# Node update 1, the second router and its routing as one stage, with a row region per expert

**Profile.** The page is one execution under the profiler, slowest core; times in us unless marked ns, Lnnn a source line. Parts: engine busy times, 40 slices in busy tenths (PEclk is TensorE's granted clock), DMA queues, the critical chain, the costliest instruction groups (busy, mean ns, idle before and its releaser), DMA issues. The chain is left out here.

```text
span 2395.4 us, 30292 instructions
## 1 busy us (share of the span) xinstructions
PE 1949.1 (81%) x5986; PEld 1013.9 (42%) x5987; DVE 1118.2 (47%) x2307; ACT 705.7 (29%) x1250; POOL 1075.6 (45%) x1183
## 2 busy tenths in 40 slices
PE   1999999998839996959999999997888841299960
PEld 1333333333716664433333333332666631166640
DVE  5232232322700002847888888886443383044433
ACT  1333333333512221413333333333122141022210
POOL 1777777776130002626766676673000045411126
PEclk9655555555869998979999999998999955599985
DMA  4333333333633331858999999996210051221114
GB/s 130 103 101 102 101 101 102 102 102 93 254 119 106 105 105 55 318 188 247 264 262 262 263 255 267 263 264 186 60 22 9 0 193 51 81 67 62 64 53 143
DMA packets 152070, 336.97 MB, mean 141 GB/s; under 512 B 27625, under 2 KB 62675, under 8 KB 151627
## 3 DMA queue, kind: packets, MB, share of 16 engines
q0 software_dynamic: 64288, 194.84, 27.7%
q1 hardware_dynamic: 87372, 140.85, 19.1%
q10 hardware_dynamic: 351, 0.64, 0.1%
HBM read 264.08 MB, written 52.48 MB: 132 GB/s over the span
## 5 line engine op out<-in xcount | busy, mean ns | idle before, releaser
L516 PE MATMUL banks<-SCR 128*128 128x257 f32 x832 | 495.8, 706 | 46.5 <-ACT SCR L481 33.0
L1099 POOL DMA_INDIRECT SCR<-src_proj,src_items x416 | 398.6, 958 | 216.9 <-DVE SCR L1157 94.2
L470 POOL DMA_INDIRECT SCR<-h_rows,src_items x416 | 409.5, 984 | 172.9 <-ACT SCR L481 75.8
L1180 PE MATMUL banks<-SCR 128*128 128x512 f32 x832 | 388.5, 610 | 17.4 <-DVE SCR L1144 14.7
L516 PEld LDWEIGHTS banks<-SCR 128*128 128x128 f32 x832 | 205.7, 307 | 336.1 <-ACT SCR L481 336.1
L1129 ACT ACTIVATE SCR<-SCR 128x1024 f32<-128x1024 f32 x208 | 220.0, 1058 | 367.8 <-DVE SCR L1157 367.8
L481 ACT ACTIVATE SCR<-SCR,w_items 128x256 f32<-128x256 f32 x416 | 211.6, 509 | 328.9 <-DMA SCR<-h_rows,src_items 327.6
L1157 DVE TENSOR_TENSOR SCR<-SCR,banks 128x1024 f32<-128x1024 f32 x208 | 253.7, 1220 | 14.3 <-PE banks L1180 3.9
L1180 PEld LDWEIGHTS banks<-SCR 128*128 128x128 f32 x832 | 150.9, 191 | 252.7 <-issue 168.9
L506 DVE TENSOR_TENSOR BIG<-BIG,banks 64x257 f32 x208 | 87.5, 421 | 363.6 <-PE banks L516 360.4
L1191 PE MATMUL banks<-SCR,zeros 128*64 128x512 f32 x832 | 201.4, 605 | 0.0
(11 more groups left out here) (273 smaller groups left out, 2308.9 us busy)
## 6 DMA issues: line engine op xcount, KB each, us to landing
BIG<-in_L_ffn_w SPq DMA_DIRECT2D x16, 1024.0 KB, 8.9
SCR<-in_attr_t SPq DMA_DIRECT2D x104, 128.0 KB, 4.0
XTRA<-in_dst_row SPq DMA_DIRECT2D x104, 128.0 KB, 4.5
SCR<-dst_proj SPq DMA_DIRECT2D x104, 128.0 KB, 5.3
BIG<-zeros SPq DMA_DIRECT2D x25, 512.0 KB, 3.7
expert_in<-zeros SPq DMA_DIRECT2D x22, 512.0 KB, 6.2
BIG<-in_L_ffn_W SPq DMA_DIRECT2D x16, 512.0 KB, 9.9
BIG<-expert_in SPq DMA_DIRECT2D x56, 128.0 KB, 2.0
```

The costliest lines, as they stand in the source:

```text
L470: nc.gpsimd.indirect_dma_start(out=rows0[:, n % R0, :], out_offset=None, in_=H0, in_offset=bass.IndirectOffsetOnAxis(ap=src_items[:, n:n + ...
L516: mm = nc.tensor.matmul(BANKS[slot][:, 0:257], S0[:, slot, t * P:(t + 1) * P], msg0[:, (slot * TPG + t) % NMSG, :], start=t == 0, stop=t = ...
L1099: nc.gpsimd.indirect_dma_start(out=f_rows[:, n % R1, :], out_offset=None, in_=PROJ, in_offset=bass.IndirectOffsetOnAxis(ap=src_items[:, n: ...
L1180: mm = nc.tensor.matmul(BANKS[t], f_cat[:, slot, t * P:(t + 1) * P], f_rhs[:, slot, :], start=True, stop=True)
```

**Starting point.**

| what | before |
|---|---|
| median of three runs | 2397.13 us |
| profiled execution | 2397.14 us, span 2395.4 us |
| TensorE busy | 1949.1 us, 81% |
| VectorE busy | 1118.2 us, 47% |
| GpSimd busy | 1075.6 us, 45% |
| ScalarE busy | 705.7 us, 29% |
| moved by DMA | 336.97 MB, mean 141 GB/s |

**Reference program.**

```python
# layer 3: messages over edges, then the node update
m   = relu(concat[h[src], h[dst], edge_attr] @ eW1 + eb1) @ eW2 + eb2
agg = segment_sum(m, dst)
x   = x + layer_norm(h + (relu(concat[h, agg] @ nW1 + nb1) @ nW2 + nb2), ln_gamma, ln_beta)   # h = layernorm(x)
# layer 4: 8 experts, each node goes to its best 2
xn  = layer_norm(layernorm(x), gamma, beta)
w   = softmax(top_k(xn @ Wr + br, 2))
x   = x + sum over the two of  w * (gelu(xn @ W1[e] + b1[e]) @ W2[e] + b2[e])
```

**Modification.** The three Blocks become one, `update1`. The 25 tiles are split in a lone first tile and six groups of four. While TensorE does the matmuls of one group, the other engines take the layernorms, router logits and ranks of the group behind it, and GpSimd scatters the rows of a group as soon as their places are known. To know a place before all nodes are counted, each expert owns a region of 3,328 rows of BUF1 (REG) and the places inside count up through PREV and TOTAL; BUF1 and Y1 grow from 7,168 to 27,520 rows (ROWS1). `experts1` takes the first row of each of its 56 tiles from a table. Y1 is cleared as well, since its places are no longer all written. The clears of BUF0 and BUF1 move to setup (62 DMAs of at most 512 KB); that of Y1 (54) takes their place in node update 0 (22 before). The two layernorms of the router are folded to one pass. The projection stores the transposed rows in DRAM (HTD), from which the update reads them instead of normalizing and transposing; its sums come in by DMA. The experts' weights are loaded during the update instead of in the router.

```diff
 T1 = (2 * NODES - E) // P + E
-TRASH1 = T1 * P
+REG = -(-(NODES + P) // P) * P
+SPARE = T1 - -(-2 * NODES // P)
+ROWS1 = E * REG + SPARE * P
...
+HTD = dram("h1_transposed", (NPAD, D))
+BUF1 = dram("expert_in1", (ROWS1 + 2 * P, D))
+Y1 = dram("expert_out1", (ROWS1, D))
...
+sp.wait_ge(a_zero, 1)
+for buf, rows in ((BUF0, TRASH0), (BUF1, ROWS1)):
+    flat = buf[0:rows, :].rearrange("(p r) d -> p (r d)", p=P)
+    width = flat.shape[1]
+    for a in range(0, width, 1024):
+        sp.dma_start(flat[:, a:min(a + 1024, width)], zeros[:, 0:min(1024, width - a)]).then_inc(zero_fill, 16)
...
+def every_tile(eng, *stages):
+    for s in range(-max(lead for _, lead in stages), NT):
+        for step, lead in stages:
+            if 0 <= s + lead < NT:
+                step(s + lead, (s + lead) % 4, (s + lead) // 4)
...
+flat = Y1.rearrange("(p r) d -> p (r d)", p=P)
+width = flat.shape[1]
+for a in range(0, width, 1024):
+    sp.dma_start(flat[:, a:min(a + 1024, width)], zeros[:, 0:min(1024, width - a)]).then_inc(y_zero, 16)
...
 sp.dma_start(PROJ[ds(n * P, P), :], pstage[:, slot, :]).then_inc(e_store[slot], 16)
+hold(sp, e_xt, n + 3)
+sp.dma_start(HTD[ds(n * P, P), :], xt3[:, slot, :]).then_inc(e_store[slot], 16)
...
-hold(sp, e_store[slot], 32 * (use + 1))
+hold(sp, e_store[slot], 48 * (use + 1))
...
 hold(act, e_T, n + 5)
 hold(act, e_pq, 2 * n + 2)
+hold(act, e_landed, n + 1)
 nc.scalar.activation(xt3[:, slot, :], BANKS[slot % 2][:, 0:D], ACT.Copy).then_inc(e_xt, 1)
...
+def sums_a(n):
+    if n >= len(SUM_A):
+        sp.wait_ge(g_T, n - len(SUM_A) + 1)
+    to = SUM_A[n % len(SUM_A)]
+    sp.dma_start(to[0:WIN, :], acc1[0:WIN, 2 * n, :]).then_inc(a_in, 16)
+    sp.dma_start(to[WIN:P, :], acc1[WIN:P, 2 * n + 1, :]).then_inc(a_in, 16)
+def sums_b(n):
+    sp.wait_ge(v_fold, n)
+    sp.dma_start(SUM_B[0:WIN, :], acc1[WIN:P, 2 * n, :]).then_inc(b_in, 16)
+    sp.dma_start(SUM_B[WIN:P, :], acc1[0:WIN, 2 * n + 1, :]).then_inc(b_in, 16)
+    if n >= 2 and n % 2 == 0 and n <= 2 * E:
+        expert_weights(n // 2 - 1)
+    if n == 20:
+        sp.dma_start(b1r, io["L1_ffn_b1"].rearrange("e h -> (e h)").partition_broadcast(P).rearrange("p (e h) -> p e h", e=E)).then_inc(h_big, 16)
+    if n == 22:
+        sp.dma_start(b2r, io["L1_ffn_b2"].rearrange("e h -> (e h)").partition_broadcast(P).rearrange("p (e h) -> p e h", e=E)).then_inc(h_big, 16)
+def expert_weights(e):
+    sp.dma_start(W1s[:, e, :].rearrange("p (c h) -> p c h", c=2), io["L1_ffn_W1"][e, :, :].rearrange("(c p) h -> p c h", p=P)).then_inc(h_big, 16)
+    sp.dma_start(W2s[:, e, :].rearrange("p (f n) -> p f n", n=D), io["L1_ffn_W2"][e, :, :].rearrange("(f p) n -> p f n", p=P)).then_inc(h_big, 16)
...
+TILES = [[0]] + [list(range(a, a + 4)) for a in range(1, NT, 4)]
...
+        def rank(g):
+            w = len(TILES[g]) * E
+            pe.wait_ge(v_mem, g + 1)
+            nc.tensor.matmul(BANKS[5][:, 0:w], upto[:], MEM.rearrange("p t e -> p (t e)")[:, 0:w], start=True, stop=False)
+            nc.tensor.matmul(BANKS[5][:, 0:w], ones[:], PREV.rearrange("p t e -> p (t e)")[:, 0:w], start=False, stop=True).then_inc(g_rank, 1)
...
+        for g, tiles in enumerate(TILES):
+            w = len(tiles) * P
+            ahead = TILES[g + 1] if g < LAST else []
+            behind = TILES[g - 1] if g else []
+            pe.wait_ge(s_at, end_of(g))
+            pe.wait_ge(v_diag, g + 1)
+            if g:
+                pe.wait_ge(s_xt, first_of(g - 1))
+            for i in range(2):
+                for c in range(4):
+                    nc.tensor.matmul(BANKS[i][:, 0:w], eW2s[:, c, i * P:(i + 1) * P], AT[:, c, 0:w], start=c == 0, stop=False)
+                nc.tensor.matmul(BANKS[i][:, 0:w], eb2s[:, i * P:(i + 1) * P], diag[:, 0:w], start=False, stop=True).then_inc(g_agg, 1)
+                if i == 0 and g > 1:
+                    rank(g - 2)
+            if g == 0:
+                pe.wait_ge(v_w, 48)
+            pe.wait_ge(s_gt, 2 * g + 2)
+            pe.wait_ge(ht_in, 16 * end_of(g))
+            for f in range(4):
+                if 4 * g + f >= 2:
+                    pe.wait_ge(s_relu, 4 * g + f - 1)
+                for c in range(4):
+                    m = nc.tensor.matmul(BANKS[2 + f % 2][:, 0:w], nW1s[:, c, f * P:(f + 1) * P], (HT if c < 2 else GT)[:, c % 2, 0:w],
+                                         start=c == 0, stop=c == 3)
+                m.then_inc(g_hid, 1)
+                if f < len(ahead):
+                    turn_sums(ahead[f])
+                if f == 1 and g > 1:
+                    pe.wait_ge(v_pos, g - 1)
+                if f == 0 and g == 1:
+                    pe.wait_ge(r_w, 112)
+                if 0 < f <= len(behind):
+                    logits(behind[f - 1], f - 1)
+                if f < len(behind):
+                    turn_rows(behind[f])
+            pe.wait_ge(s_relu, 4 * g + 4)
+            for k, n in enumerate(tiles):
+                if n > 1:
+                    pe.wait_ge(v_y, n - 1)
+                for f in range(4):
+                    m = nc.tensor.matmul(BANKS[6 + n % 2][:, 0:D], HID[:, f, k * P:(k + 1) * P], nW2s[:, f, :], start=f == 0, stop=f == 3)
+                m.then_inc(g_out, 1)
+                if k == 0 and len(behind) == 4:
+                    logits(behind[3], 3)
...
+def scatter(g):
+    pool.wait_ge(v_pos, g + 1)
+    for n in TILES[g]:
+        for a, to in enumerate((from1, from2)):
+            at = last_to[a] if n == NT - 1 else to[:, n:n + 1]
+            nc.gpsimd.indirect_dma_start(
+                out=BUF1, out_offset=bass.IndirectOffsetOnAxis(ap=at.bitcast(u32), axis=0),
+                in_=XN[n % len(XN)], in_offset=None).then_inc(q_done[n % len(XN)], 16)
+pool.wait_ge(r_w, 112)
+for n in TILES[0] + TILES[1]:
+    add_rows(n)
+for g in range(2, LAST + 1):
+    add_rows(first_of(g))
+    add_rows(first_of(g) + 1)
+    scatter(g - 2)
+    add_rows(first_of(g) + 2)
+    add_rows(first_of(g) + 3)
+scatter(LAST - 1)
+scatter(LAST)
...
+def fold(n):
+    dve.wait_ge(a_in, 32 * (n + 1))
+    dve.wait_ge(b_in, 32 * (n + 1))
+    a = SUM_A[n % len(SUM_A)]
+    nc.vector.tensor_tensor(a, a, SUM_B, ALU.add).then_inc(v_fold, 1)
...
+def a_sum(n):
+    dve.wait_ge(g_out, n + 1)
+    dve.wait_ge(p_nb, n + 1)
+    h = HS[n % len(HS)]
+    nc.vector.tensor_tensor(h, h, BANKS[6 + n % 2][:, 0:D], ALU.add).then_inc(v_y, 1)
+def b_stats(n):
+    dve.wait_ge(v_y, n + 1)
+    nc.vector.bn_stats(st1[:, n % 4, :], HS[n % len(HS)]).then_inc(v_st1, 1)
+def c_aggregate(n):
+    dve.wait_ge(v_st1, n + 1)
+    nc.vector.bn_aggr(mv1[:, n % 4, :], st1[:, n % 4, :]).then_inc(v_mv1, 1)
+def e_invert(n):
+    dve.wait_ge(s_std1, n + 1)
+    nc.vector.reciprocal(rs1[:, n % 4:n % 4 + 1], sd1[:, n % 4:n % 4 + 1]).then_inc(v_rs1, 1)
+def f_centre(n):
+    dve.wait_ge(v_mv1, n + 1)
+    h = HS[n % len(HS)]
+    nc.vector.scalar_tensor_tensor(h, h, mv1[:, n % 4, 0:1], gam, ALU.subtract, ALU.mult).then_inc(v_t1, 1)
+def g_update(n):
+    dve.wait_ge(v_rs1, n + 1)
+    dve.wait_ge(v_t1, n + 1)
+    dve.wait_ge(p_bet, n + 1)
+    nc.vector.scalar_tensor_tensor(X[:, n, :], HS[n % len(HS)], rs1[:, n % 4:n % 4 + 1], X[:, n, :], ALU.mult, ALU.add).then_inc(v_x, 1)
+def h_stats(n):
+    dve.wait_ge(v_x, n + 1)
+    nc.vector.bn_stats(st2[:, n % 4, :], X[:, n, :]).then_inc(v_st2, 1)
+def i_aggregate(n):
+    dve.wait_ge(v_st2, n + 1)
+    nc.vector.bn_aggr(mv2[:, n % 4, :], st2[:, n % 4, :]).then_inc(v_mv2, 1)
+def k_invert(n):
+    dve.wait_ge(s_std2, n + 1)
+    nc.vector.reciprocal(rs2[:, n % 4:n % 4 + 1], sd2[:, n % 4:n % 4 + 1]).then_inc(v_rs2, 1)
+def l_centre(n):
+    dve.wait_ge(v_mv2, n + 1)
+    nc.vector.scalar_tensor_tensor(HS[n % len(HS)], X[:, n, :], mv2[:, n % 4, 0:1], gam1, ALU.subtract, ALU.mult).then_inc(v_t2, 1)
+def m_rows(n):
+    slot, use = n % len(XN), n // len(XN)
+    dve.wait_ge(v_rs2, n + 1)
+    dve.wait_ge(v_t2, n + 1)
+    if use:
+        dve.wait_ge(q_done[slot], 32 * use)
+        dve.wait_ge(g_xT, n - len(XN) + 1)
+    nc.vector.scalar_tensor_tensor(XN[slot], HS[n % len(HS)], rs2[:, n % 4:n % 4 + 1], bet1, ALU.mult, ALU.add).then_inc(v_xn, 1)
...
+def members(g):
...
+    def first_best(best, onehot):
+        st(nc.vector.tensor_reduce(best, lg, AX.X, ALU.max))
+        st.wait()
+        st(nc.vector.tensor_tensor(onehot, lg, wide(best), ALU.is_equal))
+        st.wait()
+        st(nc.vector.tensor_tensor(onehot, onehot, row(expert8[:]), ALU.mult))
+        st.wait()
+        st(nc.vector.tensor_reduce(at, onehot, AX.X, ALU.min))
+        st.wait()
+        st(nc.vector.tensor_tensor(onehot, row(expert8[:]), wide(first), ALU.is_equal))
+        st.wait()
+    first_best(b1, oh1)
+    st(nc.vector.scalar_tensor_tensor(lg, oh1, -3e38, lg, ALU.mult, ALU.add))
+    st.wait()
+    first_best(b2, oh2)
+    st(nc.vector.tensor_tensor(keep2[:, TILES[g][0]:TILES[g][0] + k], b2, b1, ALU.subtract))
...
+    st(nc.vector.tensor_copy(PREV[:, 0, :], TOTAL))
+    st.wait()
+    for t in range(1, k + 1):
```

(304 more changed lines are left out.)

478 lines of the change are left out of this document (97 added, 381 removed).

**Outcome.** Change in run time: +0.69%.

| | before | after |
|---|---|---|
| median, us | 2396.46 (2393.03 to 2398.97) | 2412.54 (2411.61 to 2413.98) |
| ratio | | 1.0069, 95% interval 1.0051 to 1.0086 |
| span of the profiled execution, us | 2395.4 | 2412.1 |
| moved by DMA, MB | 336.97 | 399.19 |
| written to HBM, MB | 52.48 | 104.78 |

What follows compares the result with a forecast made beforehand. It took the order of stages as the bound before, then the slower of TensorE and VectorE per group. 125 us gained less 78 (65, 8 and 5) left 47 gained: 2350 us, range 2285 to 2412.

Steps and rivals of the forecast that it cites:

- Both mechanisms that it named: Merged stage: router, routing and scatters run behind the update's matmuls, 125 us gained; clears hold SyncE while it issues them.
- The setup term: Setup: SyncE issues 62 clears before the barrier, 1.3 us each, put at about 65 us lost.
- The term of node update 0: Node update 0: 54 clears issued instead of 22, some 8 us beyond the stage's other work.
- The term for storing the transposed rows: Projection: storing the transposed rows costs 5 us.
- The gain of the merged stage: Node update 1, router, routing and scatters: 295 us instead of 420, so 125 us gained.
- The start: Merged stage: 20 us to start and for the lone tile.
- The pace of a full group: Merged stage: 40 us per group of four tiles, TensorE about 31, VectorE about 33, waiting for each other; six groups 240.
- The end: Merged stage: 35 us for the last ranks, scatters and table.
- The way to slower that was named: Clears hold setup 79 us, first update and projection cost 24, groups take 48, gain only 77: 2423 us; slower 0.14.
- the likeliest case: Whole kernel: 125 us gained less 78 for clears and store, 47 gained, 2350 us; faster 0.83.

**Why the prediction was wrong.**

The forecast was 2350 us and faster, by 47 us: 125 gained in the merged stage (node update 1, router, routing and scatters in one), less 78 for the clears and a store. The kernel took 2412.54 us. Both mechanisms that it named did act: the merged stage became shorter, and the clears hold SyncE. The sizes failed. The gain was 78.6 us and not 125, and the two stages with clears grew by 95.2 us and not 73; only the 5 us for the store erred the other way. These errors add up to 63 us, and the forecast missed by 62.5.

**Main cause of the outcome: the clears, where they stand.** The clears of the expert input buffers (BUF0, BUF1) in setup and those of the expert output (Y1) in node update 0 are issued by SyncE inside stages that end with a barrier, and SyncE is held while DMA moves the bytes, 1.27 us for each 512 KB. Setup grew by 77.0 us, node update 0 by 18.2, more than the 78.6 us that the merged stage gave. With the same clears issued in edge sum 0 instead, a stage of gathers in which SyncE had nothing to do, the kernel took 2316.68 us: 95.9 us less than after the change and 79.8 less than before, with edge sum 0 no longer than it was (550.9 us against 554.9). With the clears of BUF0 and BUF1 alone moved it took 2338.17 us. With the clears of setup cut into twice as many DMAs of half the size, SyncE was held 85.5 us there instead of 78.9, so it is in the main the bytes and not the number of issues.

**The setup term, 65 us, should have been 77.** The forecast itself had 62 DMAs at 1.3 us, which is 81 (79 in its own way to slower), and then wrote 65; issuing them takes 78.9 us. Nothing in the trace of the kernel before spoke for the discount.

**The term of node update 0, 8 us, should have been 18.** At the forecast's own 1.3 us the 54 clears are 70 us, so 8 us beyond the other work of the stage supposes 62 us of such work. The stage lasted 49.2 us before, and 49.7 with all its clears moved out; after the change it has 67.2 us of issuing.

**The term for storing the transposed rows, 5 us, was nothing.** The projection took 117.2 us against 117.4. Its DMA share rose from 0.88 to between 0.96 and 0.99 in three stretches of 20 us, and the stage was no longer for it.

**The gain of the merged stage, 125 us, was 78.6.** This is the largest error, 46 us. The stage took 340.4 us instead of 295, and stretches of the kernel after split it (stretch in us; busy us of TensorE, its weight loads, VectorE, ScalarE and GpSimd with counts; granted clock, DMA share, GB/s):

```profile
1751.30:1789.00 37.70, 18.78 (x81) 16.11 (x81) 8.04 (x23) 6.58 (x13) 7.31 (x10) 0.64 0.87 236
1789.00:1837.90 48.90, 37.78 (x106) 20.64 (x107) 14.37 (x44) 6.75 (x13) 3.14 (x4) 0.86 0.48 134
...
1931.80:1973.40 41.60, 36.18 (x129) 21.33 (x129) 23.85 (x80) 8.66 (x22) 15.62 (x17) 0.96 0.57 165
...
2044.00:2071.30 27.30, 7.38 (x30) 5.71 (x30) 15.44 (x68) 2.89 (x9) 7.82 (x9) 0.54 0.11 39
2071.30:2081.10 9.80, 0.36 (x2) 0.26 (x2) 3.47 (x11) 0.00 (x0) 7.66 (x8) 0.50 0.26 94
2081.10:2091.70 10.60, 0.00 (x0) 0.00 (x0) 0.00 (x0) 0.00 (x0) 0.00 (x0) 0.50 0.04 13
```

- The start, up to the first full group, took 37.7 us where 20 were allowed, and the first full group 48.9 where the pace is 41.6. TensorE is idle for 30 of these 86.6 us, and its waits say for what in the main (who waited for whom, us, times, the longest):

```profile
PE banks L1363 <- DMA SCR<-in_L_gnn_eb: 11.5, 1, 11.5
...
PE banks L1363 <- DVE XTRA L1538: 6.4, 4, 3.1
...
PE banks L570 <- issue: 6.0, 1, 6.0
...
PE banks L1424 <- DVE SCR L1559: 4.0, 1, 4.0
```

Of the first wait, for weights that are loaded when the stage opens, 7.9 us lie in the stage. The second is for folds, VectorE's sums of the two halves that come in by DMA. In the third, TensorE needs the lone tile's normalized rows, which VectorE writes behind the folds of the group after next. So the DMAs of the sums, for which VectorE waits 41.2 us here, reach TensorE in the second and third, some 12 us; that is read from the waits, and no run took them away. TensorE's granted clock was lower as well, 0.64 and 0.86 of full speed in the two stretches against 0.96 at pace; in the first full group it was busy 37.8 us against 36.2, and what the clock cost in the start no run shows. It is not the experts' weights that delay the sums: with those loads moved eight tiles later the kernel took 2414.61 us and VectorE's wait 39.5.

- The pace of a full group was forecast as 40 us and is 41.6, but for other reasons than given. TensorE is busy 36.2 us, not 31, and VectorE 23.9, not 33. TensorE also waits, 4.7 us in most groups, ahead of the output product of the group's fourth tile: it needs the bank of the second, which VectorE empties only after the routing steps of the group behind.
- The end, from the last product to the next stage, took 47.7 us where 35 were allowed: the last router and ranks 27.3, the last scatters 9.8, and 10.6 in which no engine is busy. The kernel before had 8.0 us of the last kind there.

The start with the first full group missed by 27 us, the end by 13, the pace of the other five by 6.

**The way to slower that was named** had the clears hold setup for 79 us, 24 more in node update 0 and the projection, and a gain of only 77, for 2423 us. The first and last of these were nearly what happened (77.0 and 78.6); the second was 18.1. But it put the lost gain on a pace of 48 us, where the pace was 41.6, so that its 77 us came out near by luck. The forecast gave slower a chance of 0.14. Its price for the clears was their number times the rate of DMA; that of the likeliest case was lower without a reason.

The Trainium skill's page "DMA: Bandwidth & Descriptors", section "Queues, rings and completion order", says that each DMA engine takes turns between the queues it has work for, a packet at a time. The trace agrees: with the clears of BUF0 and BUF1 beside the gathers and 405 GB/s in all, GpSimd still issues 16 gathers in 20 us, each landing 7.6 us after its issue instead of 2.8, and issuing the clears takes 98.7 us instead of 78.9. The gathers take 0.35 of the DMA engines when alone, and their stage took 552.2 us with these clears against 555.1 without. So the clears were cheap beside that stage, and dear only in the stages that waited for their end.

**What to carry to other kernels.**

Work that nothing waits for still delays a stage if the engine that issues it must leave the stage; count issue time at the rate at which DMA moves the bytes, and put such transfers in a long stage where the issuing engine is idle (here 95.9 us back without one byte less). When a new layout is paid for with cleared memory, price the clears first, at bytes over the measured rate, and take nothing off that figure without a reason. In a merged pipeline the pace of the middle is the easy part to forecast: of the 46 us missed here, 40 were in filling and emptying it.

**What the runs showed that was not expected.**

- SyncE is held with only a few clears in flight, and their number is not fixed. Alone in setup, 512 KB land in 5.3 us at one each 1.27 us and 256 KB in 3.1 us at one each 0.69 us, four to five in flight. Beside the gathers of edge sum 0 the 512 KB land in 10.1 us at one each 1.59 us, and those of Y1 in 13.1 us at one each 1.70 us, six to eight.
- Gathers that land 7.5 us after their issue instead of 2.8 cost edge sum 0 nothing: GpSimd kept 16 in 20 us.
- Edge sum 0 moves another 60 MB beside its gathers and is not slower for it: 550.9 us with all the clears, 554.9 and 555.1 without.
- Clears from SBUF to DRAM run at 405 to 406 GB/s over the 79 us in setup; with all clears beside the gathers, DMA moved 406 GB/s in all from 60 to 230 us.
